# Attention regrouped to 8 heads by one 128-token tile, every engine's order written out call by call, across two layers and two feed-forward blocks

## The chip, the cores and the metric

One program runs on all 8 cores of one Trainium2 chip. Each core computes 256 of the 512 query tokens of one of 4 sequences; the cores exchange nothing. The metric is the device time of the slowest core, in microseconds. PE is the matrix engine (PEld its weight loads), DVE the vector engine, ACT the scalar engine, POOL GpSimd, SP the engine that issues most DMAs.

## The reference, cut to what matters

```
x = x + tanh(g_xattn[0]) * attention0(layernorm(x), ctx)      # 16 heads of 16, softmax, no biases
x = x + tanh(g_ffn[0])   * ffn0(layernorm(x))                 # weights rounded to -1,0,1; activations to 8-bit integers; gelu
x = x + tanh(g_xattn[1]) * attention1(layernorm(x), ctx)      # the same, with biases bq, bk, bv, bo
x = x + tanh(g_ffn[1])   * ffn1(layernorm(x))                 # relu MLP with a routed low-rank part
```

Each token's result depends on its own row of x and on all 512 rows of ctx. So 128-token tiles of queries are independent of each other through all four blocks; only keys and values, made from ctx, are shared.

## The kernel before

A core's 256 tokens are two tiles `t` of 128. Everything is raw engine code: each engine has its own list of instructions, and semaphores order them. The lists come from loops.

- **Start.** Loads, layer norm of both tiles, keys, queries. `key_stack` and `query_stack` copy K and Q into a layout (`KS`, `QS`) in which each head has spare rows; ACT and DVE evict them from PSUM.
- **Attention**, per layer: 4 groups of 4 heads by both tiles. For each head and tile `score_for_max` makes 128x512 scores and DVE's `maximum` reduces them (64 of each in all). A group's maxima are transposed and put back as a row of `QS` (`transpose_maxima`, `place_maxima`), so that `score_for_exp` gives scores less their maximum; `exp_scores` on ACT takes 512 columns of them at a time, and `times_v` multiplies by the values: four heads at once, each in its own strip of 32 PE columns, 256 tokens wide. `take_products`, `transpose_products` and `normalise` finish a group; after group 3 come `attention_columns`, `output` and `residual`. The loop first runs a ramp (`RAMP`: 16 maxima in layer 0, 12 in layer 1, with key stacks and values between them), then 16 steps of `score_for_exp`, `score_for_max` and `times_v`.
- **FFN 0** follows when both tiles have left attention: norm, quantise (`xq`), up, Gelu, maximum and rounding of the hidden values, transposes, down, residual, norm, queries of layer 1. PE meanwhile makes keys, values and key stacks of layer 1 and runs `keep_clock`, matmuls of zeros.
- **Attention 1** after that, then **FFN 1** (`z_rows` first).

POOL rounds the FFN 0 weights, splits the FFN 1 weights into high and low parts, and raises the variance to -1/2 (`rstd`), which each norm waits for.

Of the kernel before, what the change touches and what calls it, by code (L numbers as in the profile page):

```python
# [15 lines left out]
P = 128  # L16
D = 256
TQ = 256
# [6 lines left out]
HID = 1024  # L25
# [10 lines left out]
LEAD = (8, 4)  # L36
# [4 lines left out]
S2_BANKS, PVB, TB = (2, 3, 4, 7), 5, 6  # L41
MT_BANKS = (TB, TB, TB, 1)
K_BANKS = ((0, 7), (2, 4))
V_BANKS = ((5, 7), (6, 7))
XT_BANKS = (6, 2)
Q_BANKS = (7, 5)
KS_BANKS = ((1, 4, 2, 4, 2, 4, 2, 4), (3, 2, 3, 2, 6, 7, 6, 7))
QS_BANKS = ((3, 3, 3, 3), (3, 2, 3, 2))
KS_ON = ("adaaaaaa", "aaaaaaaa")
QS_ODD_ON = ("daaa", "daaa")  # L50
AT_BANKS = (0, 3)
O_BANKS = (1, 0)
XQ_BANKS = (0, 5)
UP_BANKS = (0, 3, 4, 1)
HQ_BANKS = ((2, 5), (0, 3))
DOWN_BANKS = (4, 1)
# [5 lines left out]
def build_program():  # L62
# [11 lines left out]
    bqk_d = din("bqk", (P, 2, KT))  # L74
    bvo_d = din("bvo", (2 * D,))
# [7 lines left out]
    with stack:  # L83
# [6 lines left out]
        def raw(ap):  # L90
# [10 lines left out]
        bqk, bvo = sb("bqk_s", [P, 2, KT]), sb("bvo_s", [P, 2, D])  # L101
        w1f, w2f = sb("w1f", [P, KT * HID]), sb("w2f", [P, HT * D])
        w1i, w2i = sb("w1i", [P, KT, HID], BF16), sb("w2i", [P, HT, D], BF16)
        wsum, wcol = sb("wsum", [P, 8]), sb("wcol", [P, 5])
# [14 lines left out]
        prob = sb("prob", [P, 2, GH, TQ])  # L119
        mneg = sb("mneg", [P, 2, 2, QT, P])  # L120
        U, rden, att, attT = sb("U", [P, 2, TQ]), sb("rden", [P, QT, GH]), sb("att", [P, QT, D]), sb("attT", [P, KT, TQ])
# [3 lines left out]
        tiny = sb("tiny", [P, 1])  # L125
        xq, xqT = sb("xq", [P, QT, D], BF16), sb("xqT", [P, KT, TQ], BF16)
        hid0, hq, hqT = sb("hid0", [P, QT, HID]), sb("hq", [P, QT, HID], BF16), sb("hqT", [P, HT, TQ], BF16)
        xTh, xTl = Qp[:, 0], Qp[:, 1]

        probs = [prob[:, n] for n in range(2)] + [hid0[:, n, :].rearrange("p (a t) -> p a t", a=GH) for n in range(2)]  # L130
        hid1 = hid0[:, :, :].rearrange("p t h -> p (t h)").rearrange("p (k t) -> p k t", k=HT)
# [11 lines left out]

        LOADS = ("wk0", "ctx0", "ctx1", "x", "ident", "wq0", "wv0", "gates", "ident4", "w1f", "w2f", "wo0", "wk1", "wv1",
# [8 lines left out]
        (xt_full, xt_read, q_full, q_hi, q_lo, qs_full, qs_act, qs_dve) = map(sem, (  # L153
            "xt_full", "xt_read", "q_full", "q_hi", "q_lo", "qs_full", "qs_act", "qs_dve"))
        (s1_full, s1_read, mt_full, m_act, m_dve, s2_full, exp_done, pv_done, u_ready, ut_full, rd_done, att_ready) = map(
            sem, ("s1_full", "s1_read", "mt_full", "m_act", "m_dve", "s2_full", "exp_done", "pv_done", "u_ready",
                  "ut_full", "rd_done", "att_ready"))
        (at_full, at_first, at_last, o_full, res_done) = map(sem, ("at_full", "at_first", "at_last", "o_full", "res_done"))
        (wabs, wmean, wtotal, wscale, wround, wint, wquant) = map(sem, (
            "wabs", "wmean", "wtotal", "wscale", "wround", "wint", "wquant"))  # L160
# [4 lines left out]
        (bo_scaled, x2b_ready, br_hi, br_ready, w1_hi, w1_lo, w2_hi, w2_lo, hid_hi, hid_lo) = map(sem, (  # L165
            "bo_scaled", "x2b_ready", "br_hi", "br_ready", "w1_hi", "w1_lo", "w2_hi", "w2_lo", "hid_hi", "hid_lo"))
# [11 lines left out]

        STEPS, PIECES = GROUPS * NT, GH * QT

        def piece(q):
            g, r = divmod(q, PIECES)
            return (g, *divmod(r, QT))

        def s1_bank(layer, q):

            if layer == 0:
                return q % 2, q - 2  # L190
            ramp = PIECES + LEAD[1]
            if q < ramp:
                return (0, 1, 4)[q % 3], q - 3
            return q % 2, q - 2 if q >= ramp + 2 else q - 3

        def ramp_pieces(layer):
            return [piece(q) for q in range(PIECES + LEAD[layer])]

        PER_STEP = ((1, 1, 1, 2, 1, 2, 2, 2, 2, 2), (2,) * 10)

        def pieces(layer, s):

            lo = PIECES + LEAD[layer] + sum(PER_STEP[layer][:s])
            return [piece(q) for q in range(lo, lo + sum(PER_STEP[layer][s:s + 1]))]

# [3 lines left out]

        def odd_on(layer, g, who):  # L210

            return sum(QS_ODD_ON[n].count(who) for n in range(layer)) + QS_ODD_ON[layer][:g + 1].count(who)

# [5 lines left out]
        def wait_query_stack(eng, layer, g):  # L219

            eng.wait_ge(qs_act, GROUPS * layer + g + 1 + odd_on(layer, g, "a"))
            wait(eng, qs_dve, odd_on(layer, g, "d"))

        W_STEPS, W_PARTS, W_STEP = (0, 1, 2, 3, 4, 5, 6, 7), 4, 8


        RAMP = ({1: [("keys", 0)], 3: [("keys", 1)], 4: [("queries", 1), ("stack", 2)], 5: [("stack", 3)],
                 6: [("values", 0)], 7: [("values", 1)], 9: [("stack", 4), ("queries", 2)], 10: [("stack", 5)],
                 11: [("values", 2), ("values", 3)], 12: [("stack", 6)], 13: [("queries", 3)], 14: [("stack", 7)]},
                {1: [("queries", 1)], 3: [("queries", 2)], 5: [("queries", 3)], 6: [("idle", 1)], 7: [("idle", 2)],  # L230
                 9: [("idle", 2)], 10: [("idle", 2)]})
# [5 lines left out]
        def _(sp):  # L237
# [4 lines left out]
            sp.wait_ge(ld["wv0"], DMA)  # L242
# [7 lines left out]
            sp.dma_start(bqk[:, :, :], bqk_d).then_inc(ld["bias"], DMA)  # L250
            sp.dma_start(bvo[:, :, :].rearrange("p a d -> p (a d)"), bvo_d.partition_broadcast(P)).then_inc(ld["bias"], DMA)
# [8 lines left out]
        def _(pool):  # L260
            gp = nc.gpsimd
            def rstd(n):

                pool.wait_ge(ln_var, n + 1)
                gp.tensor_tensor(rs[:, :], rs[:, :], mhalf[:, :], ALU.pow).then_inc(ln_rstd, 1)  # L265
# [7 lines left out]

            gp.memset(mhalf[:, :], -0.5).then_inc(consts, 1)
            gp.memset(raw(ksel[:, :, :, :]), 0.0).then_inc(consts, 1)
            gp.memset(raw(qsel[:, :, :, :]), 0.0).then_inc(consts, 1)
            gp.memset(mneg[:, :, :, :, :], 0.0).then_inc(m_zeros, 1)
            pool.wait_ge(consts, 3)
            rstd(0)
# [14 lines left out]

            pool.wait_ge(wscale, 2)
            for i, (w, q) in enumerate(((w1f, w1i), (w2f, w2i))):
                gp.tensor_scalar(w[:, :], w[:, :], wcol[:, i:i + 1], MAGIC, ALU.mult, ALU.add).then_inc(wround, 1)  # L297
                pool.wait_ge(wround, i + 1)
                gp.tensor_scalar(q[:, :, :].rearrange("p k o -> p (k o)"), w[:, :], 1.0, -MAGIC,
                                 ALU.mult, ALU.add).then_inc(wint, 1)  # L300
            rstd(1)
            rstd(2)

            pool.wait_ge(s1_read, 2 * STEPS + 1)
            pool.wait_ge(bo_scaled, 1)
# [1009 lines left out]
```

## Time and profile before

| | us |
|---|---|
| median of 3 runs | 157.77 (157.38 to 158.14) |
| the profiled execution, whole | 158.23 |
| its span, slowest core | 156.7 (the other cores 154.9 to 156.2) |
| busy in the span | PE 142.6, DVE 101.0, ACT 82.0, POOL 36.1 |

The span runs from the first to the last instruction of the core; the rest of the execution's time lies around it. Busy times count an instruction from start to end, and neighbours on one engine overlap: PE's busy time holds 23.7 us of `keep_clock`, and an instruction's mean duration is more than the distance to the next.

### The profile page before, as it was taken

The page shows a single profiled execution, that of the slowest core. Times are in us where ns is not written, and L with a number is a line of the kernel's source. Part 1 is how long each engine was busy: PE and PEld are TensorE (multiplying, and loading weights), DVE is VectorE, ACT ScalarE, POOL GpSimd, SP SyncE. Part 2 cuts the span into 40 slices and gives each one's busy share as a digit, 9 for nine tenths or more (in the row PEclk, how much of TensorE's full clock was granted, in tenths as well). Part 3 has the DMA queues.
Part 4 walks back from the last instruction along what each step waited for, and adds up shares of the span by engine and source line. Part 5 has one row for each costly group of instructions (what it writes and reads, how often), then busy time and mean ns, then how long its engine had stood idle before and what let it go on. Part 6 is the DMA issues. An engine that isn't in the chain of part 4 may idle for free.

```text
span 156.7 us, 3075 instructions; the slowest of 8 cores (154.9 to 156.7 us)
## 1 busy us (share of the span) xinstructions
PE 142.6 (91%) x872; PEld 85.4 (55%) x872; DVE 101.0 (64%) x220; ACT 82.0 (52%) x156; POOL 36.1 (23%) x35
## 2 busy tenths in 40 slices
PE   5878999699989999989999977899999999999992
PEld 1345587464535445664464554554555455489691
DVE  5407877879998366795956179888886135412762
ACT  0726177877465764338890346458485920121820
POOL 7161000000000792100001019999900000100000
PEclk9999999999999999999999999999999999999999
DMA  3936999990000000000000000000000000000002
GB/s 94 190 135 197 287 263 334 337 211 26 4 0 0 0 4 0 0 2 0 0 6 0 0 0 0 4 0 2 2 4 0 0 4 0 0 2 4 0 0 69
DMA packets 3440, 8.54 MB, mean 55 GB/s; under 512 B 768, under 2 KB 1280, under 8 KB 2912
## 3 DMA queue, kind: packets, MB, share of 16 engines
q1 hardware_dynamic: 2704, 7.49, 17.4%
q10 hardware_dynamic: 720, 0.85, 1.7%
q8 instruction: 8, 0.13, 0.4%
q14 instruction: 8, 0.07, 0.1%
HBM read 8.08 MB, written 0.26 MB: 53 GB/s over the span
## 4 chain that ended last, share of the span: by engine, by line
PE 72%; DVE 10%; issue 7%; DMA 5%; ACT 3%; POOL 0%; DVEq 0%; SPq 0%; ACTq 0%; POOLq 0%
PE PS L970 11%; PE PS L983 10%; PE PS L939 9%; PE PS L851 5%; DMA ctxT_s<-ctxT 5%; PE PS L890 4%; PE PS L859 4%; PE PS L1205 4%; PE PS L880 4%; PE PS L952 3%; DVE mneg L604 3%; PE PS L1236 3%; PE PS L908 2%; PE PS L1084 2%; PE PS L994 2%
## 5 line engine op out<-in xcount | busy, mean ns | idle before, releaser
L604 DVE TENSOR_REDUCE mneg<-PS 128x1 f32<-128x512 f32 x64 | 41.5, 686 | 7.2 <-PE PS L939 6.0
L939 PE MATMUL PS<-KS,QS 128*128 128x512 f32 x64 | 27.4, 444 | 2.4 <-DVE QS L595 1.6
L970 PE MATMUL PS<-QS,KS 128*128 128x512 f32 x64 | 24.3, 430 | 2.2 <-ACT KS L371 1.4
L851 PE MATMUL PS<-idle 128*128 128x512 bf16 x88 | 23.7, 409 | 1.9 <-DVE idle L534 1.9
L338 ACT ACTIVATE QS<-PS 64x512 fp32r<-64x512 f32 (+1 forms) x22 | 13.0, 589 | 13.9 <-PE PS L952 11.3
L393 ACT ACTIVATE prob<-PS 128x512 f32<-128x512 f32 x32 | 16.9, 607 | 5.5 <-PE PS L970 5.5
L393 ACT ACTIVATE hid<-PS 128x512 f32<-128x512 f32 x32 | 17.3, 619 | 1.1 <-PE PS L970 0.6
L970 PEld LDWEIGHTS PS<-QS,KS 128*128 128x128 f32 x64 | 11.1, 188 | 11.3 <-issue 10.4
L939 PEld LDWEIGHTS PS<-KS,QS 128*128 128x128 f32 x64 | 11.6, 188 | 10.1 <-issue 8.6
L851 PEld LDWEIGHTS PS<-idle 128*128 128x128 bf16 x88 | 8.6, 104 | 12.2 <-issue 6.0
L265 POOL TENSOR_TENSOR rs<-rs,mhalf 128x2 f32<-128x2 f32 x4 | 2.8, 699 | 46.9 <-DVE rs L549 46.9
L371 ACT ACTIVATE KS<-PS,krow 128x512 fp32r<-128x512 f32 x15 | 9.8, 690 | 4.6 <-PE PS L880 4.5
L297 POOL TENSOR_SCALAR w1f<-w1f,wcol 128x2048 f32<-128x2048 f32 x1 | 2.0, 1985 | 39.4 <-DVE wcol L694 39.4
L880 PE MATMUL PS<-Kp,ksel 128*128 128x512 f32 x32 | 10.1, 417 | 0.5 <-ACT KS L371 0.5
L983 PE MATMUL PS<-prob,VS 128*32 128x256 f32 x128 | 10.2, 391 | 0.0
L983 PE MATMUL PS<-hid,VS 128*32 128x256 f32 x128 | 9.7, 387 | 0.0
L859 PE MATMUL PS<-ctxT_s,wk_s 128*128 128x512 f32 x16 | 8.2, 606 | 1.5 <-DMA ctxT_s<-ctxT 1.5
L890 PE MATMUL PS<-wv_s,ctxT_s 128*128 128x256 f32 x32 | 7.6, 379 | 0.0
L890 PEld LDWEIGHTS PS<-wv_s,ctxT_s 128*128 128x128 f32 x32 | 6.0, 190 | 1.3 <-issue 0.5
L880 PEld LDWEIGHTS PS<-Kp,ksel 128*128 128x128 f32 x32 | 5.5, 188 | 2.2 <-issue 1.4
L1205 PE MATMUL PS<-Qp,W1h 128*128 128x256 f32 x32 | 6.5, 291 | 0.0
L612 DVE CAST QS<-PS 1x512 fp32r<-1x512 f32 x8 | 5.6, 698 | 1.1 <-PE PS L952 0.8
(151 smaller groups left out, 219.0 us busy)
## 6 DMA issues: line engine op xcount, KB each, us to landing
W<-ffn_w SPq DMA_DIRECT2D x2, 1024.0 KB, 14.7
w1f<-ffn_w SPq DMA_DIRECT2D x1, 1024.0 KB, 7.2
w2f<-ffn_w SPq DMA_DIRECT2D x1, 1024.0 KB, 9.9
ctxT_s<-ctxT SPq DMA_DIRECT2D x2, 256.0 KB, 7.7
wo_s<-wo SPq DMA_DIRECT2D x2, 256.0 KB, 10.7
BRf<-ranks_out SPq DMA_DIRECT2D x1, 480.0 KB, 17.0
X<-x SPq DMA_DIRECT2D x1, 256.0 KB, 3.9
wk_s<-wk ACTq DMA_DIRECT2D x1, 256.0 KB, 4.4
```

The costliest lines, as they stand in the source:

```text
L338: A.activation(dst, src, ACT.Copy, **scale).then_inc(s, 1)
L371: A.activation(KS[:, p, :], PS[:, KS_BANKS[layer][p], :], ACT.Identity, bias=krow[:, 0:1]).then_inc(ks_act, 1)
L393: A.activation(probs[T % len(probs)][:, 2 * pr:2 * pr + 2, :].rearrange("p a t -> p (a t)"), PS[:, S2_BANKS[i % len(S2_BANKS)], :], ACT.Ex ...
L604: V.tensor_reduce(mneg[:, g % 2, j // 2, qt, col:col + 1], PS[:, s1_bank(layer, PIECES * g + QT * j + qt)[0], :], AX.X, ALU.max, negate=Tr ...
L851: mm(PS[:, bank, 0:cols], idle[:, 0:P], idle[:, 0:cols], start=True, stop=True)
L859: last = mm(PS[:, K_BANKS[layer][o], :], wk[layer][:, k, o * P:(o + 1) * P], ctxT[:, k, :], start=(k == 0), stop=(k == KT - 1))
L880: last = mm(PS[:, bank, :], ksel[:, part, b, :], Kp[:, part, o, :], start=(part == 0), stop=(part == 1))
L890: last = mm(PS[:, V_BANKS[layer][b], t * D:(t + 1) * D], ctxT[:, k, tile * P:(tile + 1) * P], wv[layer][:, k, :], start=(k == 0), stop=(k ...
L939: mm(PS[:, bank, :], QS[:, GH * g + j, qt * P:(qt + 1) * P], KS[:, 2 * g + j // 2, :], start=True, stop=True).then_inc(s1_full, 1)
L970: mm(PS[:, S2_BANKS[i % len(S2_BANKS)], :], KS[:, 2 * g + pr, tt * P:(tt + 1) * P], QS[:, GH * g + 2 * pr:GH * g + 2 * pr + 2, :].rearrang ...
L983: last = mm(PS[32 * j:32 * j + 32, PVB, 0:TQ], VS[:, tt, GH * g + j, :], probs[T % len(probs)][:, j, :], start=(tt == 0), stop=(tt == NT - ...
L1205: mm(hidden(b), w[:, k, b * P:(b + 1) * P], xp[:, k, :], start=(b % 2 == 0 and k == 0 and w is W1h and xp is xTh), stop=False)
```

## The change

The attention groups become 8 heads by one tile: group `N` is (layer, tile, half of the heads). `times_v` becomes 8 matmuls of 128 tokens, two per strip, and `score_for_exp` two matmuls of 256 columns. All loops over steps are replaced by one list of calls per engine, in which tile 0's way through output, FFN 0 and the queries of layer 1 stands among tile 1's attention, and tile 1's FFN 0 among the maxima of layer 1. Norms, quantising, Gelu and residuals are called per tile. `keep_clock` stays only at the start (15) and at the end of attention 1 (21). The value bias is no longer added to V: POOL spreads it (`bvr`), PE multiplies it by Wo (`value_bias`), DVE adds it to the output bias. POOL's weight work is cut into pieces of 512 or 1024 columns. `wv0` is loaded by SP after `wk0` has landed, not by ACT; SP's large loads wait for `ctx1` instead of `wv0`. U, attT and layer 1's V are evicted by ACT instead of DVE; ACT sums the first FFN weights. The score banks for exp go from 4 to 3.

```diff
-LEAD = (8, 4)
+LEAD = 4
-S2_BANKS, PVB, TB = (2, 3, 4, 7), 5, 6
+S2_BANKS, PVB, TB, FB = (2, 3, 4), 5, 6, 7
...
-            sp.wait_ge(ld["wv0"], DMA)
+            sp.wait_ge(ld["wk0"], DMA)
+            sp.dma_start(wv[0][:, :, :], wv_d[0]).then_inc(ld["wv0"], DMA)
+            sp.wait_ge(ld["ctx1"], DMA)
...
+            def rstd(k):
+
+                pool.wait_ge(ln_var, k + 2)
+                t = LN[k][1]
+                gp.tensor_tensor(rs[:, t:t + 1], rs[:, t:t + 1], mhalf[:, t:t + 1], ALU.pow).then_inc(ln_rstd, 1)
...
+            high_w1(0)
+            value_bias()
+            high_w1(1)
+            round_weights(0, 0)
+            rank_rows()
+            integer_weights(0, 0)
+            round_weights(0, 1)
+            round_weights(1, 0)
+            round_weights(1, 1)
+            integer_weights(0, 1)
+            integer_weights(1, 0)
+            integer_weights(1, 1)
+            rstd(0)
...
+            def gelus(t):
+
+                load_table(ACT.Gelu, 2 * t + 1)
+                act.wait_ge(xs_chain, 3 * t + 3)
+                for h in range(2):
+                    act.wait_ge(up_full, 2 * t + h + 1)
+                    A.activation(hid0[:, h * 512:(h + 1) * 512], PS[:, UP_BANKS[t][h], :], ACT.Gelu,
+                                 scale=gs1[:, t:t + 1]).then_inc(gelu, 1)
+                load_table(ACT.Exp, 2 * t + 2)
...
+                for a in range(2):
+                    for j in range(GH):
+                        h = GH * a + j
+                        last = mm(PS[32 * j:32 * j + 32, PVB, a * P:(a + 1) * P], VS[:, tt, PIECES * hh + h, :],
+                                  probs[T % len(probs)][:, h, :], start=(tt == 0 and a == 0), stop=(tt == NT - 1 and a == 1),
+                                  tile_position=(0, 32 * j))
...
+                for pp in range(2):
+                    p = GH * hh + 2 * b + pp
+                    last = mm(PS[:, S2_BANKS[i % len(S2_BANKS)], pp * TQ:(pp + 1) * TQ], KS[:, p, tt * P:(tt + 1) * P],
+                              QS[:, 2 * p:2 * p + 2, tokens(t)], start=True, stop=True)
...
+            exp_scores(28)
+            exp_scores(29)
+            keys(1, 0)
+            quantised_columns(0)
+            gelus(0)
+            exp_scores(30)
+            exp_scores(31)
+            round_half(0)
...
+            maximum(36)
+            hidden_maxima(1)
+            hidden_integers(1)
+            maximum(37)
...
+            output(1, 1)
+            keep_clock(6, 1)
+            keep_clock(9, 1)
+            columns(2, 1)
+            keep_clock(6, 1)
```

PE, from the last `times_v` of layer 0 to the down product of FFN 0. Before: `L983` is `times_v`, `L1084` output, `L859` and `L890` keys and values of layer 1, `L880` key stacks, `L851` `keep_clock`, `L1125` up, `L1137` transposes of the hidden values, `L1146` down.

```order
L983 MATMUL PS<-hid,VS 32x256 x8
L1084 MATMUL PS<-wo_s,attT 128x256 x2
L994 MATMUL PS<-ident_s,U 128x128 x2
...
L890 MATMUL PS<-wv_s,ctxT_s 128x256 x8
L880 MATMUL PS<-Kp,ksel 128x512 x8
L851 MATMUL PS<-idle 128x512 x3
L1114 MATMUL PS<-identb,xq 128x128 x4
L851 MATMUL PS<-idle 128x512 x2
L1125 MATMUL PS<-w1i,xqT 128x512 x8
...
L1146 MATMUL PS<-w2i,hqT 128x256 x16
```

After, the same place for tile 0: `L1222` is `score_for_exp`, `L1242` `times_v`, `L1083` keys of layer 1, `L1311` and `L1324` the quantised columns and up, `L1338` the hidden transposes, `L1347` down.

```order
L1222 MATMUL PS<-QS,KS 128x256 x4
L1311 MATMUL PS<-identb,xq 128x128 x2
L1324 MATMUL PS<-w1i,xqT 128x512 x4
L1242 MATMUL PS<-prob,VS 32x128 x8
L1083 MATMUL PS<-ctxT_s,wk_s 128x512
L1256 MATMUL PS<-ident_s,U 128x128 x2
L1242 MATMUL PS<-prob,VS 32x128 x8
L1083 MATMUL PS<-ctxT_s,wk_s 128x512
L1106 MATMUL PS<-Kp,ksel 128x512 x2
L1242 MATMUL PS<-prob,VS 32x128 x16
L1338 MATMUL PS<-identb,hq 128x128 x8
L1347 MATMUL PS<-w2i,hqT 128x256 x8
```

Tile 0's up product has moved ahead of tile 1's last four `times_v`, each of which is now 8 matmuls of 128 tokens where 4 of 256 stood.

ACT at the end of layer 0. Before: `L393` is the exp, `L342` the load of another function table, `L467` Gelu, `L371` key stacks.

```order
L393 ACTIVATE hid<-PS 128x512 x4
L338 ACTIVATE U<-PS 128x256
L342 ACTIVATE tiny<-magic 128x1
L349 ACTIVATE Kp<-PS,bqk_s 128x512 x2
L371 ACTIVATE KS<-PS,krow 128x512 x4
L338 ACTIVATE xqT<-PS 128x2x128 x2
L467 ACTIVATE hid<-PS,gs 128x512 x4
```

After: `L452` is the exp, `L399` the table load, `L492` Gelu, `L499` the rounding of half the hidden values.

```order
L452 ACTIVATE prob<-PS 128x512 x4
L406 ACTIVATE Kp<-PS,bqkv_s 128x512
L395 ACTIVATE xqT<-PS 128x2x128
L399 ACTIVATE tiny<-magic 128x1
L492 ACTIVATE hid<-PS,gs 128x512 x2
L399 ACTIVATE tiny<-magic 128x1
L452 ACTIVATE prob<-PS 128x512 x2
L499 ACTIVATE hid<-hid,magic,hsc 128x512
L395 ACTIVATE U<-PS 128x256
```

The last two exps of layer 0 have moved behind tile 0's Gelu and behind both table loads.

## Rows read from the trace of the kernel before

**Rows 1.** The profile page, part 4: the chain that ended last, shares by engine.

```profile
PE 72%; DVE 10%; issue 7%; DMA 5%; ACT 3%; POOL 0%; DVEq 0%; SPq 0%; ACTq 0%; POOLq 0%
```

**Rows 2.** Windows: stretch; length; busy us (count) of PE, PEld, DVE, ACT, POOL; clock.

```profile
15.30:31.40 16.10, 14.52 (x64) 10.59 (x65) 12.93 (x20) 9.83 (x16) 0.00 (x0) 1.00 0.99 301
31.40:57.60 26.20, 25.45 (x185) 12.69 (x189) 20.27 (x44) 18.48 (x35) 5.73 (x3) 1.00 0.16 37
57.60:91.70 34.10, 31.30 (x168) 18.44 (x161) 22.44 (x61) 17.38 (x30) 3.43 (x4) 1.00 0.00 1
101.10:127.00 25.90, 25.76 (x198) 13.25 (x198) 18.06 (x36) 17.38 (x34) 12.27 (x4) 1.00 0.00 1
127.00:137.00 10.00, 9.81 (x49) 5.09 (x50) 4.49 (x15) 1.09 (x3) 0.70 (x1) 1.00 0.01 2
```

**Rows 3.** Chain that ended last, in order of time: start us, us, what.

```profile
19.00 0.47 PE PS L925 x4
...
31.41 0.70 PE PS L970 x2
...
33.67 0.57 PE PS L983 x8
34.24 0.43 PE PS L970
...
40.17 0.24 PE PS L970
...
125.56 1.43 PE PS L983 x24
126.99 1.06 PE PS L1084 x4
...
130.46 1.10 PE PS L1084 x4
131.56 3.24 PE PS L851 x15
...
136.98 0.64 PE PS L1178 x8
```

**Rows 4.** Groups by line, shapes apart: busy us, mean ns.

```profile
L604 DVE TENSOR_REDUCE mneg<-PS 128x1 f32<-128x512 f32 x64 | 41.5, 686 | 7.2 <-PE PS L939 6.0
...
L700 DVE TENSOR_SCALAR w1i<-w1i 128x2048 bf16<-128x2048 bf16 x1 | 2.3, 2337 | 0.0
...
L700 DVE TENSOR_SCALAR w2i<-w2i 128x2048 bf16<-128x2048 bf16 x1 | 0.7, 686 | 0.0
```

**Rows 5.** Timeline, all engines, of a steady stretch: start us, us, instruction.

```profile
107.76 2.07 ACT L393 ACTIVATE prob<-PS 128x512 f32<-128x512 f32 x4 [0.54 <-PE PS L970]
...
108.23 1.29 DVE L604 TENSOR_REDUCE mneg<-PS 128x1 f32<-128x512 f32 x2 [0.26 <-PE PS L939]
...
108.75 0.16 PEld L983 LDWEIGHTS PS<-hid,VS 128*32 128x32 f32 x8 [0.35 <-issue]
```

**Rows 6.** Timeline, the first reduction of layer 0.

```profile
15.90 2.71 DVE L604 TENSOR_REDUCE mneg<-PS 128x1 f32<-128x512 f32 x4
```

**Rows 7.** Timeline, from the end of attention 0 to the queries of layer 1.

```profile
62.93 0.91 DVE L559 SCALAR_TENSOR_TENSOR X<-PS,tg,X 128x256 f32<-128x256 f32 x2 [0.94 <-PE PS L1084]
...
65.20 0.70 POOL L265 TENSOR_TENSOR rs<-rs,mhalf 128x2 f32<-128x2 f32 x1 [5.41 <-DVE rs L549]
...
69.08 0.49 DVE L741 TENSOR_SCALAR xq<-xn 128x256 bf16<-128x256 f32 x2
...
73.17 2.42 ACT L467 ACTIVATE hid<-PS,gs 128x512 f32<-128x512 f32 x4 [0.56 <-PE PS L1125]
...
78.87 1.28 ACT L342 ACT_TABLE_LOAD   x1
...
81.11 1.91 PE L1146 MATMUL PS<-w2i,hqT 128*128 128x256 bf16 x16
...
87.60 1.97 PE L908 MATMUL PS<-xnT,wq_s 128*128 128x256 f32 x8 [0.19 <-ACT xnT L338]
```

More of the change, by code:

```diff
@@ L489, in _ @@
-            attention(1)
-            for t in range(QT):
-                columns(2, t, xTh, xh_done)
+            query_stack(1, 0)
+            key_stack(0, 2)
+            keys(0, 1)
+            key_stack(0, 3)
+            values(0)
+            key_stack(0, 4)
+            key_stack(0, 5)
+            weight_sums(0)
+            place_maxima(0, 0)
+            weight_sums(1)
+            key_stack(0, 6)
+            key_stack(0, 7)
+            values(1)
+            exp_scores(0)
+            gates()
@@ new lines, in _ @@
+            maximum(30)
+            normalise(1)
+            add_bias()
+            maximum(31)
+            place_maxima(3, 1)
+            residual(0)
+            norm(0)
+            quantise(0)
+            clip_weights(0)
+            clip_weights(1)
+            keys(1, 0)
+            hidden_maxima(0)
+            hidden_integers(0)
+            normalise(2)
+            hidden_columns(0)
+            normalise(3)
+            keys(1, 1)
+            residual(1)
+            norm(1)
@@ new lines, in _ @@
+            residual(2)
+            project(0)
+            norm(2)
+            quantise(1)
+            maximum(32)
+            maximum(33)
+            maximum(34)
+            maximum(35)
+            maximum(36)
+            hidden_maxima(1)
+            hidden_integers(1)
+            maximum(37)
+            hidden_columns(1)
+            maximum(38)
+            maximum(39)
+            residual(3)
+            maximum(40)
+            norm(3)
+            maximum(41)
+            maximum(42)
@@ L799, in hidden_low @@
+            maximum(61)
+            maximum(62)
+            maximum(63)
+            normalise(5)
+            residual(4)
+            norm(4)
+            normalise(6)
+            low_columns(0)
+            normalise(7)
+            residual(5)
+            norm(5)
+            low_columns(1)
             def hidden_low(p):
@@ new lines, in output, with quantised_columns @@
+            def output(layer, t):
+                pe.wait_ge(ld[f"wo{layer}"], DMA)
+                pe.wait_ge(at_read, 2 * QT * layer + 2 * t + 2)
+                for k in range(KT):
+                    last = mm(PS[:, AT_BANKS[layer][t], D:2 * D], attT[:, k, tokens(t)], wo[layer][:, k, :],
+                              start=(k == 0), stop=(k == KT - 1))
+                last.then_inc(o_full, 1)
+            def quantised_columns(t):
+                pe.wait_ge(identb_done, 1)
+                pe.wait_ge(xint, t + 1)
+                for k in range(KT):
+                    last = E.transpose(PSb[:, XQ_BANKS[t], k * P:(k + 1) * P], xq[:, t, k * P:(k + 1) * P], identb[:, :])
+                last.then_inc(xqt_full, 1)
@@ new lines, in up @@
+            def up(t):
+                pe.wait_ge(wquant, 1)
+                pe.wait_ge(xqt_read, t + 1)
+                if t == 0:
+                    pe.wait_ge(s1_read, UNITS)
+                for h in range(2):
+                    if t == 1 and h == 1:
+                        wait_query_stack(pe, 5)
+                    for k in range(KT):
+                        last = mm(PS[:, UP_BANKS[t][h], :], xqT[:, k, tokens(t)],
+                                  w1i[:, k, h * 512:(h + 1) * 512], start=(k == 0), stop=(k == KT - 1))
+                    last.then_inc(up_full, 1)
@@ L1089, in _, with down @@
+            def down(t):
+                pe.wait_ge(wquant, 2)
+                pe.wait_ge(th_act, t + 1)
+                pe.wait_ge(th_dve, t + 1)
+                for k in range(HT):
+                    last = mm(PS[:, FB, 0:D], hqT[:, k, :], w2i[:, k, :], start=(k == 0), stop=(k == HT - 1))
+                last.then_inc(dn_full, 1)
             pe.wait_ge(idle_set, 1)
@@ L1152, in _ @@
-            columns(1)
-            keep_clock(2, HQ_BANKS[0][1])
-            for o in range(KT):
-                queries(1, o)
-            keep_clock(2, 0)
-            query_stack(1, 0)
-            attention(1)
-            keep_clock(15, K_BANKS[1][1])
-            columns(2)
-            keep_clock(6, K_BANKS[1][1])
+            query_stack(1)
+            key_stack(0, 2)
+            score_for_max(0)
+            score_for_max(1)
+            keys(0, 1, 0)
+            keys(0, 1, 1)
+            score_for_max(2)
@@ new lines, in _ @@
+            output(0, 0)
+            score_for_exp(24)
+            score_for_exp(25)
+            times_v(10)
+            times_v(11)
+            score_for_exp(26)
+            score_for_exp(27)
+            keys(1, 0, 0)
+            score_for_exp(28)
+            score_for_exp(29)
+            keys(1, 0, 1)
+            score_for_exp(30)
+            score_for_exp(31)
+            quantised_columns(0)
+            up(0)
+            times_v(12)
+            keys(1, 1, 0)
+            transpose_products(2)
@@ new lines, in _ @@
+            times_v(13)
+            keys(1, 1, 1)
+            key_stack(1, 0)
+            times_v(14)
+            times_v(15)
+            hidden_columns(0)
+            transpose_products(3)
+            down(0)
+            attention_columns(0, 1, 0)
+            attention_columns(0, 1, 1)
+            output(0, 1)
+            key_stack(1, 1)
+            columns(1, 0)
+            key_stack(1, 2)
+            project(0)
+            key_stack(1, 3)
+            values(1, 0, 0)
+            query_stack(4)
@@ new lines, in _ @@
+            score_for_exp(54)
+            attention_columns(1, 0, 1)
+            transpose_maxima(7)
+            score_for_exp(55)
+            output(1, 0)
+            times_v(25)
+            score_for_exp(56)
+            score_for_exp(57)
+            times_v(26)
+            score_for_exp(58)
+            score_for_exp(59)
+            times_v(27)
+            score_for_exp(60)
+            score_for_exp(61)
+            score_for_exp(62)
+            columns(2, 0)
+            times_v(28)
```

1433 lines of the change are left out of this document (827 added, 606 removed).

## Prediction

> **What bounds the kernel now.** I read the chain first, then the windows between the places that it names, then the pace of each engine inside a window. The chain lies on PE for 72% of the span and on no other engine for more than 10% [rows 1]; the reader should not conclude that the kernel is full of matmuls, since PE's stretches there include `keep_clock`. The windows show two kinds of stage [rows 2]. In the two steady attention stretches, 26.2 and 25.9 us, PE is busy nearly throughout, DVE 18 to 20 us and ACT 17 to 18. Between them lie 34.1 us of FFN 0 and projections. There PE is busy only because it makes layer 1's keys and values early and then fills with zeros; what ends the waits is the path residual, POOL's power, norm, quantise, up, Gelu, rounding, down, norm, queries [rows 7], most of it one small instruction after another on DVE and ACT. The 10.0 us after attention 1 are of the same kind [rows 2].
>
> The pace inside a steady stretch: score matmuls of 512 columns follow each other at 0.24 us, `times_v` takes 0.57 and the score matmul behind it 0.43 instead of 0.24 [rows 3]. A reduction lasts 0.686 us [rows 4] but two take 1.29, so they stand 0.60 apart; four exps take 2.07, 0.49 apart [rows 5]. A step of two exps, two maxima and one `times_v` is then 1.53 us on PE, 1.2 on DVE, 1.0 on ACT: PE leads, the others are not far behind.
>
> **The change, stage by stage.** Times are from the span's start, and each is built on the one before.
>
> *To the first exp: 27.6 instead of 31.41* [rows 3]. The reductions begin 0.7 later than at 15.90 [rows 6], as a second odd query stack stands ahead of them on DVE: 16.6. Ahead of the first `score_for_exp` now stand 14 maxima instead of 16; the last two need the reductions up to the twelfth. DVE does 12 reductions (0.64 each between its two paces, 7.7), the low part of K, one weight sum and one placing (0.7 each, 2.1): 26.4. The old ramp left DVE idle 3.2 of its 16.1 us [rows 2]; the new PE list has the same keys, values and key stacks but two query stacks less before this point, so I give it 1.2 of such waits. Between 26.4 (no waits) and 29.6 (all the old ones).
>
> The loads that SP issues move too: `wv0` goes behind `wk0`, all large loads behind `ctx1` instead of `wv0`. They start up to 2 us earlier; nothing on this path waits for them before or after, so I take nothing, within -0.7 and +0.3.
>
> *Tile 0 out of attention 0: about 52.* From the first exp to `output(0,0)` PE's list holds 24 exps and 18 maxima (before, for the whole layer, 32 and 16), 10 `times_v` instead of 16, the same three maxima transposes. From 26.2 [rows 2]: less 6 x 0.24 and 6 x 0.57, plus two query stacks (0.47 each), `output` and `value_bias` (1.06 each) and a second weight mean (0.3) [rows 3]: 26.2 - 1.4 - 3.4 + 3.3 = 24.7, so 52.3. DVE's list there (20 reductions, 12; stacks, placings, sums, scales, two `normalise`, the bias, 8) and ACT's (26 exps, 13; 10 others, 5) are shorter and hide behind PE. Splitting `score_for_exp` into two halves costs PE nothing that I count: the columns are the same.
>
> POOL is passed by here: `rstd(0)` stands behind all weight pieces, and `rank_rows` behind the first. I put them done near 51, 2 us before the first variance; if they are late, norm, quantise and all that DVE holds behind them wait with them. `clip_weights(0)` took 2.34 us while POOL rounded beside it and its twin 0.69 without [rows 4]; I take 0.7, hidden behind the next transposes, and keep +1.6.
>
> *To the first maximum of layer 1: 75.1, where it was 91.7* [rows 2]. This is one tile's path, so each paired row counts about half plus its hops. Residual to quantised took 6.6 us for two tiles (62.93 to 69.57), 4.7 for one. Transposes, copy and the table load with its dummy activation: 2.4. Two Gelus 1.3, the load back 1.5, the two exps left behind it 1.1, rounding 0.8. Integers, transposes, copy: 1.5; down 1.0. Residual to norm 2.9, columns and copy 0.8, Q 2.0, its evictions 1.1, query stack 0.5, its two copies on ACT 1.1 [rows 7]. Sum 22.7; it hides layer 1's keys, half its key stacks and values, and tile 1's end of attention, whose `times_v` wait for the exps behind Gelu. Without that cover the 20 us or so of PE work would come on top.
>
> *To the first exp of layer 1: 92.1.* ACT sets this. Up to it stand 18 evictions at 0.60 apart [rows 7], 10.8, and two table loads, 3.0; I add 3.2 for its waits on `down(1)`, on the norm before `columns(1,1)` and on Q of tile 1. DVE's reductions 33 to 44 and tile 1's FFN 0 run meanwhile; `maximum(37)` and all later ones queue behind `hidden_integers(1)`, which waits for Gelu, but ACT is later than they are. 14 without waits, 20 if the waits double.
>
> *Steady stretch of layer 1, to the last `times_v`: 120.5.* From 25.9 [rows 2], with one maximum less and two query stacks, `output(1,0)` and tile 0's columns more (0.9 + 1.06 + 0.4), and the last three `times_v` no longer back to back as in the run of 1.43 [rows 3] (0.3): 28.4.
>
> *Tail and FFN 1: 149.4.* From the last `times_v` to `z_rows` it was 126.99 to 136.98 [rows 3]. One tile's residual, norm and copies save about 1.3; two attT copies in a row cost 0.5; the 15 fills stay, 3.24. I take 9.2: 129.7. From `z_rows` to the end nothing changes: 156.7 - 136.98 = 19.7. POOL's low parts of W1 and W2 are due there and end before 125.
>
> The span falls from 156.7 to 149.4, the profiled execution from 158.23 to 150.9. The median shown is 0.3% under that execution, so 150.5.
>
> **One cost that the trace doesn't show: `times_v` at 128 tokens.** Sixteen PE instructions instead of eight (each product is two passes), half as long. Below: the columns are the same, and 24 instructions back to back took 1.43, 0.48 per call [rows 3]; weight loads can hide, eight took 0.16 together [rows 5]. Above: 1.43/24 is 0.060 per instruction, and if that is a floor per instruction, 16 cost 0.95. I take the lower end, 0.48 to 0.57, because four strips at 256 columns explain 0.060 without any floor. The Trainium skill, "TensorE: Matmul & The Clock Gate", section "Back-to-back issue gap", gives about 81 ns for each pair of weight load and matmul at 128 columns in a stream; the trace's 60 ns is already below that, and by the page's figure a call would cost an estimated 1.3 us and the whole change would be a loss.
>
> **Rivals.**
> - *`times_v` pays per instruction (slower).* At 0.95 instead of 0.48, the 26 calls on PE-bound stretches (10 in layer 0, 16 in layer 1) add 12.2: 162.7. Gain turns to loss from 0.28 more per call. For it: nothing in the trace runs faster than 0.060 per instruction. Against: the above.
> - *The clock falls.* Before, fills held PE busy from 57.6 to 91.7, at granted clock 1.00 [rows 2]. Now PE has gaps of up to 2 us between 54 and 75 and no fills. At 1.2 GHz instead of 2.4 the 7.4 us of PE work on that path (transposes, up, down, output, Q and its stack) double: 157.9; held until 92, more. Against: in no gap do I find PE without work for longer, and about 20 of 24 us are busy. The same page, section "Part 1: The HAM clock gate", says that the throttled clock is the default and activity releases it; the trace shows a clock of 1.00 with the fills and cannot show it without.
> - *The lists interlock better.* PE's own work from 15.3 to the last `times_v`, at the paces above, is 31 us of scores (128 x 0.24), 18 of `times_v` (32 x 0.57) and an estimated 40 of keys, values, stacks, projections, transposes and FFN 0: 89 of the 105 us that I allow. If half of the waits that I put between 52 and 92 vanish, 6 us less: 144.5.
> - *Overlap is lost again.* ACT's exps 30 and 31 hold `times_v(15)`, U and tile 1's output; if tile 0's path is late by 8 us, for instance on POOL, the gain is gone: 158.
>
> **How the numbers follow.** Forecast, 147 to 154.5 around 150.5: 0.55. Interlock better, under 147: 0.16. Clock: 0.12. `times_v` per instruction: 0.11. Overlap lost: 0.06. A change under 0.5% is about what these runs can't tell from none. Faster: the first two, a half-felt clock or lateness 0.07: 0.78. Same 0.08, slower 0.14. The range from 145 to 158.5 leaves out 0.07 below and 0.12 above.
>
> **What would show it.** The first exp near 27.6, tile 0's first residual near 52, the first layer-1 reduction near 75 and the first layer-1 exp near 92; `times_v` at 0.5 to 0.6; granted clock 1.00 between 50 and 92; PE, not DVE, ending most waits in the steady stretches; `z_rows` to end 19.7. I am wrong if `times_v` takes over 0.76, if the clock falls in the middle, or if the stretch from 52 to 92 is not about 40 us.

## The result and the profile after

The time falls from 157.78 us (157.13 to 158.24, 16 runs) to 156.53 us (155.36 to 157.55, 16 runs): ratio 0.9926, 95% interval 0.9900 to 0.9951. The forecast was 150.5. The direction was right, but of a forecast gain of 7.3 us only 1.25 came. The profiled execution took 157.14 us, its slowest core 155.5.

The cores come first: span and mean granted clock of each. In the kernel before, all eight stood at 0.997 to 1.000.

```profile
core 0: 152.5 us, clock 0.978
core 1: 155.5 us, clock 0.967
core 2: 151.2 us, clock 0.989
core 3: 152.1 us, clock 0.989
core 4: 151.1 us, clock 0.989
core 5: 151.9 us, clock 0.989
core 6: 153.7 us, clock 0.978
core 7: 154.5 us, clock 0.967
```

No core has the full clock, and the cores with less of it are the longer ones. The best core is 4.4 us ahead of the one that is measured. The page shows where the clock goes: of part 2 the slices of PE and of its clock, of part 4 the shares of the chain, of part 5 the reduction.

```profile
PE   5988999999999989869793978999999859999993
...
PEclk9999999999999999999999599999999975899999
...
PE 74%; DVE 7%; issue 7%; ACT 5%; DMA 4%; ACTq 0%; POOL 0%; DVEq 0%; POOLq 0%
...
L753 DVE TENSOR_REDUCE mneg<-PS 128x1 f32<-128x512 f32 x64 | 42.3, 687 | 8.1 <-PE PS L1185 7.1
```

A slice is 3.9 us. There are two falls of the clock, the first in the slice from 85.5 us, the second from 124 to 136. The slice ahead of the first has a 3 in the PE row, and the second begins in a slice with a 5. The chain still lies on PE as in [rows 1], and the reductions wait for PE (7.1 of 8.1 us), so the steady stretches are what the prediction took them for.

By stage, core 1 (the slowest). The windows run from the first layer-0 maximum (15.83 on the chain; PE's row of it begins at 15.67) to the first exp, the first layer-1 maximum, the first layer-1 exp, the end of the last `times_v`, `z_rows` and the end; the clock is the third value from the right. They answer to [rows 2].

```profile
15.83:28.25 12.42, 12.07 (x49) 7.95 (x48) 11.17 (x19) 8.56 (x15) 0.41 (x1) 1.00 1.00 317
28.25:76.07 47.82, 43.52 (x446) 31.26 (x447) 35.17 (x86) 34.34 (x68) 17.93 (x18) 1.00 0.10 26
76.07:94.20 18.13, 14.67 (x70) 9.65 (x70) 13.07 (x27) 11.86 (x20) 3.40 (x5) 0.91 0.00 1
94.20:123.94 29.74, 29.12 (x374) 21.52 (x372) 17.15 (x33) 25.30 (x50) 10.77 (x11) 1.00 0.01 2
123.94:136.08 12.14, 9.78 (x32) 4.61 (x32) 3.04 (x10) 1.33 (x4) 1.40 (x2) 0.72 0.00 0
136.08:155.50 19.42, 16.58 (x142) 14.85 (x142) 7.88 (x20) 5.98 (x18) 0.00 (x0) 1.00 0.05 15
```

Core 4, the shortest, has the same stages with one difference:

```profile
74.86:92.72 17.86, 14.55 (x69) 9.57 (x70) 13.01 (x27) 11.84 (x20) 3.40 (x5) 0.90 0.00 1
...
122.44:131.65 9.21, 6.80 (x32) 3.41 (x32) 3.05 (x10) 1.32 (x4) 1.42 (x2) 1.00 0.00 0
```

Its tail takes 9.21 us at full clock; core 1's takes 12.14 at 0.72. The chain of core 1 (start, length, what) answers to [rows 3]:

```profile
34.80 0.57 PE PS L1242 x16
35.38 0.43 PE PS L1185
```

`times_v` (L1242) takes 0.57 us with 16 instructions of 128 tokens as it took with 8 of 256, and the score behind it 0.43 as before. That answers the price that the trace of before could not show.

**The two falls, seen on PE.** First the middle, core 4, PE's timeline (in brackets the idle time ahead of a row and what ended it):

```profile
64.66 1.03 PE L1347 MATMUL PS<-w2i,hqT 128*128 128x256 bf16 x8 [0.20 <-ACT hqT L395]
...
83.19 1.09 PE L1338 MATMUL PS<-identb,hq 128*128 128x128 bf16 x8 [2.02 <-DVE hq L839]
...
85.72 1.64 PE L1347 MATMUL PS<-w2i,hqT 128*128 128x256 bf16 x8
```

PE has nothing to do for 2.02 us, because `hidden_columns(1)` (L1338) waits for tile 1's integers, behind Gelu and its table load. Then the down product takes 1.64 us; tile 0's, the same 8 matmuls at full clock, took 1.03 (first row). Now the tail, core 1:

```profile
124.97 0.41 PE L1256 MATMUL PS<-ident_s,U 128*128 128x128 f32 x2 [1.03 <-ACT U L395]
...
126.34 0.45 PE L1295 MATMUL PS<-ident_s,att 128*128 128x128 f32 x1 [0.74 <-DVE att L769]
127.31 2.05 PE L1302 MATMUL PS<-wo_s,attT 128*128 128x256 f32 x4 [0.52 <-ACT attT L395]
129.15 5.34 PE L1071 MATMUL PS<-idle 128*128 128x512 bf16 x15
```

After three waits of 1.03, 0.74 and 0.52 us `output` takes 2.05 us and the 15 fills 5.34; on core 4, with the same three waits, `output` took 1.10 and the fills 3.19 (14 of the 15 are in its records). A window inside those fills shows the level that was granted, 0.50, which is 1.2 of 2.4 GHz:

```profile
129.00:132.00 3.00, 3.00 (x8) 1.06 (x7) 1.35 (x5) 0.00 (x0) 0.56 (x1) 0.50 0.00 0
```

The kernel before had fills at this very place:

```profile
128.10 1.46 PE L851 MATMUL PS<-idle 128*128 128x512 bf16 x6
...
129.62 0.81 PE L851 MATMUL PS<-idle 128*128 128x512 bf16 x3
```

The change leaves 21 of the 30 fills of that tail; these nine, between the transposes, are the ones that are gone.

### The profile page after: what moved, and what is told of

The parts are those of the page before. It is cut to its first block, busy times and chain, and to the rows that moved or that the text cites. A ratio compares the mean times of both kernels' runs of the same rounds, so it can differ in the third digit from the quotient of the medians.

```text
span 155.5 us, 3815 instructions; the slowest of 8 cores (151.1 to 155.5 us)
## 1 busy us (share of the span) xinstructions
PE 138.4 (89%) x1154; PEld 96.6 (62%) x1154; DVE 94.5 (61%) x207; ACT 94.3 (61%) x184; POOL 40.7 (26%) x54
## 4 chain that ended last, share of the span: by engine, by line
PE 74%; DVE 7%; issue 7%; ACT 5%; DMA 4%; ACTq 0%; POOL 0%; DVEq 0%; POOLq 0%
PE PS L1242 11%; PE PS L1222 11%; PE PS L1185 11%; PE PS L1083 4%; DMA wk_s<-wk 4%; PE PS L1071 4%; PE PS L1646 4%; PE PS L1106 3%; PE PS L1166 3%; PE PS L1677 3%; PE PS L1302 2%; PE PS L1196 2%; DVE mneg L753 2%; PE PS L1347 2%; PE PS L1256 2%
## 5 line engine op out<-in xcount | busy, mean ns | idle before, releaser
L452 ACT ACTIVATE prob<-PS 128x512 f32<-128x512 f32 x64 | 35.0, 599 | 8.6 <-PE PS L1222 6.8
L1222 PE MATMUL PS<-QS,KS 128*128 128x256 f32 x128 | 25.7, 306 | 0.2
L1222 PEld LDWEIGHTS PS<-QS,KS 128*128 128x128 f32 x128 | 19.5, 188 | 5.4 <-issue 4.4
L1242 PE MATMUL PS<-prob,VS 128*32 128x128 f32 x512 | 19.4, 278 | 0.0
L254 POOL TENSOR_TENSOR rs<-rs,mhalf 128x1 f32<-128x1 f32 x6 | 3.3, 551 | 60.6 <-DVE rs L794 60.6
L1242 PEld LDWEIGHTS PS<-prob,VS 128*32 128x32 f32 x512 | 12.4, 109 | 5.8 <-issue 4.7
L1071 PE MATMUL PS<-idle 128*128 128x512 bf16 x36 | 12.6, 524 | 1.9 <-DVE idle L708 1.9
L1106 PE MATMUL PS<-Kp,ksel 128*128 128x512 f32 x32 | 12.1, 461 | 0.0
L1071 PEld LDWEIGHTS PS<-idle 128*128 128x128 bf16 x36 | 4.6, 131 | 9.0 <-issue 7.8
L1083 PE MATMUL PS<-ctxT_s,wk_s 128*128 128x512 f32 x16 | 8.3, 610 | 0.7 <-DMA wk_s<-wk 0.7
L1166 PE MATMUL PS<-Qp,qsel 128*128 128x256 f32 x32 | 5.5, 292 | 1.3 <-DVE Qp L717 0.7
L1302 PE MATMUL PS<-wo_s,attT 128*128 128x256 f32 x16 | 5.2, 455 | 1.2 <-ACT attT L395 1.2
```

What stands on the lines that cost most here:

```text
L452: A.activation(probs[T % len(probs)][:, GH * b:GH * (b + 1), :].rearrange("p a t -> p (a t)"), PS[:, S2_BANKS[i % len(S2_BANKS)], :], ACT. ...
L1071: mm(PS[:, bank, 0:cols], idle[:, 0:P], idle[:, 0:cols], start=True, stop=True)
L1083: last = mm(PS[:, K_BANKS[layer][o], :], wk[layer][:, k, o * P:(o + 1) * P], ctxT[:, k, :], start=(k == 0), stop=(k == KT - 1))
L1106: last = mm(PS[:, bank, :], ksel[:, part, b, :], Kp[:, part, o, :], start=(part == 0), stop=(part == 1))
L1166: last = mm(dst, qsel[:, part, 2 * k + b, :], Qp[:, part, :, tokens(t)], start=(part == 0), stop=(part == 1))
L1222: last = mm(PS[:, S2_BANKS[i % len(S2_BANKS)], pp * TQ:(pp + 1) * TQ], KS[:, p, tt * P:(tt + 1) * P], QS[:, 2 * p:2 * p + 2, tokens(t)], s ...
```

## Experiments

Ratios are to the kernel before, run on the same chip.

**e1: the tail's nine fills put back.**

```diff
 times_v(31)
+pe.wait_ge(s1_read, 2 * UNITS)
+keep_clock(4, 1)
 transpose_products(7)
 attention_columns(1, 1, 0)
+keep_clock(3, 1)
 attention_columns(1, 1, 1)
+keep_clock(2, 1)
 output(1, 1)
```

> The changed kernel with nine more fills (9 x 0.213 us, the pace of the old ones) in PE's list of the tail of attention 1: four behind the last times_v, three between the two attention_columns, two ahead of output. They stand where PE idled 1.03, 0.73 and 0.52 us. Theory A (the granted clock falls to half at 125 to 129 on four of the eight cores because PE idles just ahead, and the slowest core is always one of those): no core shows the fall there, the tail is 9.2 to 9.8 us on all cores instead of 9.2 to 12.1, the slowest core's span is 152 to 153 instead of 155.5, and the time falls by 2 to 3 us to about 154, ratio to the kernel before 0.975. Rival B (the fall has another cause than the idle time): the same cores keep their tails of 11 to 12 us, time 156.5 or a little more, ratio 0.992. Rival C (the fills themselves delay the tail more than the clock gives back): tail 11 us on all cores at full clock, time near 156.

153.97 us, ratio 0.9768 (0.9744 to 0.9791); the spans are 151.2 to 152.2. The middle stage and the tail of core 2 (152.2, with core 5 the longest):

```profile
76.10:93.63 17.53, 14.78 (x69) 9.81 (x70) 13.03 (x27) 11.83 (x20) 3.40 (x5) 0.90 0.00 1
...
123.34:132.70 9.36, 8.94 (x41) 3.99 (x41) 3.05 (x10) 1.32 (x4) 1.42 (x2) 1.00 0.00 0
```

The tail is 9.36 us at clock 1.00, and 2.6 us of the time come back. Theory A holds: nothing but zeros was added, and the kernel is faster. The middle fall stands on seven of the eight cores. Core 6 has the same wait and keeps the clock, its down product taking 1.05:

```profile
84.77 0.88 PE L1338 MATMUL PS<-identb,hq 128*128 128x128 bf16 x8 [2.01 <-DVE hq L839]
...
86.64 1.05 PE L1347 MATMUL PS<-w2i,hqT 128*128 128x256 bf16 x8
```

Over the five runs of this version, 27 of the 40 cores' spans have a mean clock of 0.986 to 0.989, the other 13 have 1.000.

**e2: eight fills in the middle.**

```diff
 values(1, 1, 1)
 key_stack(1, 4)
+pe.wait_ge(att_ready, 4)
+keep_clock(8, TB)
 hidden_columns(1)
```

> The changed kernel with eight fills (1.7 us) ahead of tile 1's hidden transposes in FFN 0, where PE stood idle for about 2 us near 81 to 83 while it waited for Gelu, rounding and integers of tile 1. Theory A (that idle time brings the fall of the granted clock at 83 to 88, which all eight cores show): the clock stays at 1.00 there, first layer-1 maximum to first layer-1 exp takes 16.5 to 17 us instead of 17.6 to 18.1, everything behind comes about 1 us earlier; but the tail's fall remains, so the time goes to about 155.5, ratio 0.986. Rival B (the fall costs nothing because ACT sets this stage, not PE): the clock is 1.00 and the stage stays at 17.6 to 18.1, ratio 0.992.

155.30 us, ratio 0.9827 (0.9795 to 0.9859). Its slowest core:

```profile
76.20:92.84 16.64, 14.87 (x76) 9.48 (x78) 13.03 (x27) 11.84 (x20) 3.39 (x5) 1.00 0.00 1
...
122.65:133.49 10.84, 8.29 (x32) 4.07 (x32) 3.06 (x10) 1.32 (x4) 1.32 (x2) 0.84 0.01 2
```

The middle is at full clock and takes 16.64 us instead of the changed kernel's 17.7 to 18.1, within what theory A expected: rival B falls, ACT does not cover the loss. The tail's fall remains, on six cores.

**e3: both sets of fills.** The two edits together.

> The two sets of fills together. Theory A (both falls come from idle time and both cost): granted clock 1.00 up to the last part of FFN 1 on all cores, slowest span 151 to 152, time 152.5 to 153, ratio 0.968. Rival B (one of the falls costs nothing, or the fills take back what the clock gives): 154 to 156.5, ratio 0.976 to 0.992. If the forecast's own base was too low by 1.5 us in the steady stretch and 0.6 at the start, and nothing else was wrong, the time with both falls gone is the forecast plus these, 150.5 + 2.1 = 152.6.

153.00 us (152.60 to 153.19), ratio 0.9697 (0.9673 to 0.9722): the fastest version, 3.5 us under the changed kernel. All eight cores show clock 1.000, with spans of 150.3 to 151.3. The slowest, by stage:

```profile
15.73:28.31 12.58, 12.21 (x49) 8.10 (x48) 11.34 (x19) 8.74 (x15) 0.00 (x0) 1.00 1.01 308
28.31:76.12 47.81, 43.52 (x446) 31.27 (x447) 35.18 (x86) 34.36 (x68) 18.34 (x18) 1.00 0.11 32
76.12:92.78 16.66, 14.97 (x78) 9.48 (x78) 13.03 (x27) 11.86 (x20) 3.40 (x5) 1.00 0.00 1
92.78:122.61 29.83, 29.19 (x375) 21.65 (x374) 17.14 (x33) 25.30 (x50) 10.87 (x11) 1.00 0.01 2
122.61:131.86 9.25, 8.89 (x41) 3.96 (x41) 3.04 (x10) 1.33 (x4) 1.30 (x2) 1.00 0.01 2
131.86:151.30 19.44, 16.58 (x142) 14.85 (x142) 7.88 (x20) 5.98 (x18) 0.00 (x0) 1.00 0.04 14
```

What sets the middle stage at full clock is seen on this core's chain (start, length, what):

```profile
80.42 0.59 ACT hid L492
...
81.71 0.69 DVE ha L821
...
86.53 0.90 PE PS L1347 x8
...
91.60 1.11 PE PS L1149 x8
```

These are tile 1's Gelu, its hidden maxima, its down product and its queries, with its rounding, its norm and three of layer 1's reductions between them. Of the stage's 16.66 us ACT has 2.8 on the chain, DVE 6.0 and PE 5.0; the rest is time between instructions. Tile 1's way through FFN 0 and to its queries ends this stage, not ACT's list.

**e4: the kernel before without its fills** (but the 15 at the start).

```diff
-                for _ in range(n):
+                for _ in range(n if (n, bank) == (15, 5) else 0):
```

> The kernel before with its fills taken out of FFN 0, the queries of layer 1 and the tail (the first 15 at the start stay). Theory A (without fills a kernel of this kind loses the clock where PE idles): granted clock falls between 57.6 and 91.7 and again in the tail, the stretch from the last times_v of layer 0 to the first maximum of layer 1 grows beyond 34.1 us by the PE work on its path (about 7 us at full clock), the time rises by 3 to 10 us to 161 to 168. Rival B (the fills did nothing for the time): 157 to 158, ratio 1.00, or even faster by the fills that stood ahead of ready work.

164.40 us, ratio 1.0421 (1.0393 to 1.0450). From the first layer-0 exp to the first layer-1 maximum, in three pieces, then (last row) from `z_rows` to the end:

```profile
30.58:74.00 43.42, 41.01 (x258) 22.28 (x258) 33.05 (x77) 26.65 (x50) 8.44 (x5) 1.00 0.10 21
74.00:78.00 4.00, 0.59 (x6) 0.24 (x4) 3.69 (x12) 3.41 (x7) 0.00 (x0) 1.00 0.01 2
78.00:94.39 16.39, 11.31 (x51) 7.84 (x49) 5.97 (x16) 5.91 (x11) 0.69 (x1) 0.69 0.00 1
...
139.83:162.90 23.07, 20.03 (x142) 17.90 (x142) 7.88 (x20) 5.96 (x18) 0.00 (x0) 0.83 0.04 13
```

PE is busy 0.59 of 4 us, and behind that the clock is 0.69. The three pieces make 63.8 us, where the kernel before needs 60.3 for them; FFN 1 takes 23.1 instead of 19.7, because a second fall, out of the tail, reaches into it. So before's fills were worth 6.6 us, and what cost the changed kernel its gain is seen on the other kernel too. The Trainium skill, "TensorE: Matmul & The Clock Gate", section "Part 1: The HAM clock gate", says that the throttled clock is the default and activity releases it; this run agrees: with nothing but fills taken out the mean clock from 78.00 to 94.39 us is 0.69.

**e5: the old order of the loads.**

```diff
-sp.wait_ge(ld["wk0"], DMA)
-sp.dma_start(wv[0][:, :, :], wv_d[0]).then_inc(ld["wv0"], DMA)
-sp.wait_ge(ld["ctx1"], DMA)
+sp.wait_ge(ld["wv0"], DMA)
...
-act.dma_start(ident[:, :], ident_d).then_inc(ld["ident"], DMA)
 act.dma_start(wk[0][:, :, :], wk_d[0]).then_inc(ld["wk0"], DMA)
+act.dma_start(ident[:, :], ident_d).then_inc(ld["ident"], DMA)
...
+act.dma_start(wv[0][:, :, :], wv_d[0]).then_inc(ld["wv0"], DMA)
```

> The changed kernel with the loads in the order of the kernel before: wk0 first on ACT's queue and ident behind it, wv0 last on ACT's queue instead of on SP's, and SP's large loads waiting for wv0 instead of wk0 and ctx1. Theory A (the new order delays the start: the chain of the changed kernel goes through the load of wk0, 6.6 us from issue to landing against 4.4 before, and the first maxima's scores start at a median of 15.1 us over the cores against 14.4): the first scores start 0.4 to 0.8 earlier, everything behind moves with them, time 155.8 to 156.2, ratio 0.989. Rival B (as the prediction took it: worth nothing, the landing of ctx sets the start): no difference, ratio 0.992. Rival C (the large loads then start later and what waits for them, such as the sums of the weights, comes late): 157 or more.

156.55 us, ratio 0.9924 (0.9896 to 0.9952), as the changed kernel's. The first maxima's scores start at a median of 15.3 us over the cores (15.1 in the changed kernel), and the chain of its slowest core begins with ctx instead of wk0:

```profile
1.50 7.03 DMA ctxT_s<-ctxT
```

Theory A was mine and it falls. That wk0 stood in the chain of the changed kernel did not mean that the start waits for it alone: wk0 now lands at a median of 5.1 us instead of 7.4, but the first half of ctx at 7.5 instead of 7.0, and the start needs both.

**e6: both sets of fills and the old loads.** The edits of e3 and e5.

> Both sets of fills and the old order of the loads. If the gains add: the 153.0 us of both sets, less 0.4 to 0.8: 152.4, ratio 0.966. If the order of the loads is worth nothing: 153.0, ratio 0.970.

153.21 us, ratio 0.9712 (0.9695 to 0.9729): nothing beyond e3. The order of the loads is worth nothing here either.

**e7: in the tail only the four fills behind the last `times_v`,** with the eight of the middle.

> Both sets of fills, but in the tail only the four behind the last times_v, which fill the first and longest idle time (1.03 us); the idle times of 0.73 and 0.52 us ahead of the second attention_columns and of output stay. Theory A (the longest idle time alone brings the fall): no fall on any core, time 152.6 to 153.0, a little under the full set, ratio 0.969. Rival B (the idle times act together, as PE only runs short transposes between them): some cores fall again, later than before, and the time is 154 to 155.5, ratio 0.976 to 0.985.

153.22 us, ratio 0.9718 (0.9699 to 0.9736), no tail longer than 9.4 us. The tail of its slowest core:

```profile
122.85 1.04 PE L1071 MATMUL PS<-idle 128*128 128x512 bf16 x4
...
125.36 0.30 PE L1295 MATMUL PS<-ident_s,att 128*128 128x128 f32 x1 [0.73 <-DVE att L769]
126.18 1.10 PE L1302 MATMUL PS<-wo_s,attT 128*128 128x256 f32 x4 [0.52 <-ACT attT L395]
```

`output` takes 1.10 us with the waits of 0.73 and 0.52 still there. No core shows the fall, as theory A has it, though the time lies 0.2 above its range. Four fills do what nine do, within the intervals. That the longest wait brings the fall by itself is not shown: with it went nearly half of the tail's idle time (1.03 of 2.29 us).

**e8: real work in the middle instead of fills,** with the tail's nine.

```diff
 key_stack(1, 4)
+key_stack(1, 5)
 hidden_columns(1)
 score_for_max(39)
-key_stack(1, 5)
 down(1)
```

> The changed kernel with the tail's nine fills, and in place of the eight fills of the middle real work: key_stack(1, 5) stands ahead of the hidden transposes of tile 1 instead of behind the next score. It takes some 0.7 of the 2.0 us that PE idles there. Theory A (any PE work counts, and half of the idle time left is still enough to bring the fall): the clock still falls near 84 on most cores, time 153.7 to 154.0, as with the tail's fills alone. Rival B (what is left of the idle time, some 1.4 us, is too little to bring the fall): clock 1.00, stage from first layer-1 maximum to first exp at 16.5 us, time 152.7 to 153.1, and the kernel needs no fills there.

153.32 us, ratio 0.9722 (0.9701 to 0.9744). PE on core 1, and then on core 2:

```profile
84.27 0.89 PE L1338 MATMUL PS<-identb,hq 128*128 128x128 bf16 x8 [1.54 <-DVE hq L839]
...
86.10 1.69 PE L1347 MATMUL PS<-w2i,hqT 128*128 128x256 bf16 x8 [0.26 <-ACT hqT L395]
```

```profile
84.36 0.89 PE L1338 MATMUL PS<-identb,hq 128*128 128x128 bf16 x8 [1.56 <-DVE hq L839]
...
86.20 1.03 PE L1347 MATMUL PS<-w2i,hqT 128*128 128x256 bf16 x8 [0.26 <-ACT hqT L395]
```

With the idle time cut to 1.5 us the clock fell on five cores and stayed on three (their middle stage is 16.6 us); idle time is equal on cores 1 and 2, the outcome is not. Neither theory as written: the fall is neither certain nor gone. The interval lies beside that of e1 and overlaps that of e3, so how much of the middle's cost this order wins back is open.

## Why the prediction was wrong, point by point

All times in us, each stage from the one before. The forecast is the prediction's; before is from the trace of its slowest core (first layer-1 exp at 99.59); the others are from the windows above (core 4's first two stages, its steady one and its last from the same view).

| stage | before | forecast | after, core 1 | after, core 4 | e3, core 1 |
|---|---|---|---|---|---|
| to the first exp | 31.4 | 27.6 | 28.25 | 27.05 | 28.3 |
| to the first layer-1 maximum | 60.3 | 47.5 | 47.8 | 47.8 | 47.8 |
| to the first layer-1 exp | 7.9 | 17.0 | 18.1 | 17.9 | 16.7 |
| to the last `times_v` | 27.4 | 28.4 | 29.7 | 29.7 | 29.8 |
| to `z_rows` | 10.0 | 9.2 | 12.1 | 9.2 | 9.25 |
| to the end | 19.7 | 19.7 | 19.4 | 19.4 | 19.4 |
| span | 156.7 | 149.4 | 155.5 | 151.1 | 151.3 |

- **The step that failed: what stands behind tile 1's Gelu, and with it the clock.** The sum for the first exp of layer 1 gave the stage to ACT and let "tile 1's FFN 0 run meanwhile". The chain of e3 shows the reverse: tile 1's path through FFN 0 ends the stage, and PE has nothing to do for 2.02 us until tile 1's integers come. Behind that wait the clock fell on all eight cores of the profiled execution. In the tail, "the 15 fills stay" overlooked that nine others go. The prediction had the clock as a rival at 0.12, placed "between 54 and 75" on the path of tile 0, and held against it that no gap is longer than 2 us. From 58 to 76.1 the clock was 1.00, with no idle time of PE over 0.80 us; where a gap did reach 2 us, the clock fell on these eight cores and on most of e1's. Priced by e1 to e3 on the time: the tail 2.6, the middle 1.2, both 3.5. With both gone, e3's 153.0 is still 2.5 over the forecast; where that lies is told below.
- **The slowest of eight cores.** In the profiled execution the tail's fall comes on four cores of eight, the one in the middle on all. The median core is at 152.3, the metric takes 155.5. The tail's fall costs core 1 2.9 us, and 2.6 of them came back on the time when e1 took it away: a cost that only some cores have is paid nearly in full.
- **The steady stretch was mis-sized by 1.4.** The prediction summed from the first layer-1 exp but took its base, 25.9, from a window that begins at 101.10 [rows 2]. The old layer-1 exps begin at 99.59, so the base was 27.4; with the 2.5 of additions that gives 29.9, and 29.7 to 29.8 was measured. The additions were right as a sum, their starting point was not.
- **The start missed by 0.7 on the slowest core.** The reductions begin at 16.77 there, near the forecast 16.6, but in the median over the cores they begin 1.3 later than before (16.2 against 15.0), not 0.7: the first scores start 0.8 later (15.1 against 14.4), in part because PE's list now has a second query stack (0.47 on the chain) ahead of them; e5 and e6 exclude the loads as the cause. From the first reduction to the first exp 11.5 us pass where the sum had 11.0. DVE's own work is as summed and its waits are shorter than the 1.2 allowed (0.7 by its rows), but two scores stand between the twelfth reduction and the first `score_for_exp`, 0.94 with the time ahead of them, which the sum left out.
- **Right, or right in number only.** `times_v` came at the lower end of its bounds, so the per-instruction rival is refuted at 0.57. The Trainium skill, "TensorE: Matmul & The Clock Gate", section "Back-to-back issue gap", gives about 81 ns for each pair of weight load and matmul at 128 columns in a stream, by which a call would have cost an estimated 1.3 us. That does not fit this case: 0.57 for 16 instructions is 0.036 each, and the measurement decides. The tail without its fall (9.2) and FFN 1 (19.4 for 19.7) came as forecast. The first exp to the first layer-1 maximum is 47.8 for 47.5, partly by luck: to the end of `output(0, 0)` at 52.29 it is 0.7 less than summed, from there on 1.1 more. The middle without its fall is 16.7 for 17.0, but not for the reason given, as the first point says: that is luck. POOL was in time with almost nothing to spare: its last weight piece ends 0.15 before tile 0's variance, not 2 (the clip of the weights takes 0.69 as assumed). "The lists interlock better" and "overlap is lost" are both refuted by the 47.8 and the 16.7 behind it.

The books close: e3's span is 1.9 over the forecast, 0.7 at the start, 0.3 in tile 0's path and 1.4 in the steady stretch, less 0.3 in the middle and 0.3 in FFN 1, and 0.05 in the tail. The other 0.6 of the time's 2.5 lies in the step from the profiled execution to the median: the forecast took 0.4 off, and e3's median came 0.2 above its profiled 152.83. The changed kernel's slowest core is 4.2 above e3's: 1.5 in the middle and 2.9 in the tail, less 0.2 elsewhere.

What stays open: why of two cores with the same list and the same idle time one falls and the other does not (core 6 of e1, e8, and the four and four of the tail). So the waits are shown to bring the falls, since filling them removed both, but not which wait will bring one.

## What to carry to other kernels

When a change takes out fills or moves work together, list every place where PE waits afterwards, one by one, and ask what it does in the meantime; here some 2 us of waiting cost 1.2 to 2.9 us behind it. Before giving a stage to one engine, follow the chain to what ends it. Sum a stage from the same event at which its base begins. On eight cores price a loss that comes only on some of them as if it came on all.

## What the runs showed of the hardware

- Idle times of PE of 2.02 us in one piece (eight cores of eight in the changed kernel's profile, seven of eight in e1's), of 1.5 us (five of eight, e8), or of 1.03, 0.74 and 0.52 with only short transposes between (four of eight) were followed by a granted clock of 0.50 (1.2 instead of 2.4 GHz); idle times of up to 0.80 us between longer work, from 58 to 76, were not.
- The tail's fall lengthened `output` from 1.10 to 2.05 us and the fills behind it from 3.19 (14 records, core 4) to 5.34 (15, core 1).
- Adding 17 fills of zeros (3.6 us of PE work at 0.213 each) shortens the kernel by 3.5 us and narrows the spread of its runs from 2.2 us (155.36 to 157.55, 16 runs) to 0.6 (152.60 to 153.19, 4 runs).
- Matmuls of 128 columns in four 32-column strips went at 0.036 us each.
